# A decoder layer on one core: the lists of turns, the lists of both ends and the PSUM banks replaced

**Profiler page.** One profiled execution on the slowest core, in us unless ns is written; L12 is line 12 of the kernel. 1 busy time (PEld: TensorE's weight loads), 2 busy tenths in 40 slices (PEclk: granted clock), 3 DMA queues, 4 the chain that ended last, 5 costly groups with the idle time before them and its releaser, 6 DMA issues.

```text
span 2523.3 us, 55761 instructions
## 1 busy us (share of the span) xinstructions
PE 2298.3 (91%) x20672; PEld 1916.4 (76%) x20672; DVE 1889.0 (75%) x4586; ACT 1429.9 (57%) x4586; POOL 730.9 (29%) x1069
## 2 busy tenths in 40 slices
PE   5899999999999999999999999999999999999964
PEld 4677777887778787777887777888777788777743
DVE  4677777777778877777877778787777777777753
ACT  4446566556556555656655656655656655555632
POOL 2122223322223332222332322332222332222321
PEclk8999999999999999999999999999999999999976
DMA  4012011111111111101111101112101111111111
GB/s 116 18 43 51 22 48 35 52 51 51 32 37 37 49 51 51 42 28 43 43 52 51 43 27 51 35 51 51 51 21 48 35 51 51 51 33 29 35 34 42
DMA packets 267473, 109.94 MB, mean 44 GB/s; under 512 B 215235, under 2 KB 248259, under 8 KB 267203
## 3 DMA queue, kind: packets, MB, share of 16 engines
q1 hardware_dynamic: 258498, 89.61, 14.3%
q10 hardware_dynamic: 8704, 16.78, 1.8%
HBM read 89.57 MB, written 16.78 MB: 42 GB/s over the span
## 4 chain that ended last, share of the span: by engine, by line
PE 70%; DVE 12%; ACT 9%; POOL 3%; issue 2%; SPq 2%; DMA 1%; POOLq 0%; DVEq 0%; ACTq 0%
PE ps_g L672 55%; PE ps_g L680 12%; PE ps_s L672 4%; ACT p_a L1025 2%; ACT p_all L1025 2%; DVE x_tok L1368 2%; DVE ln_stat_a L1275 2%; ACT decay L1025 1%; DVE x L1381 1%; SPq L648 1%; DVE neg_max L1312 1%; POOL ln_rstd_a L1645 1%; POOL p_all L1743 1%; ACT pt_all L1214 1%; ACT x_t_hi L1025 1%
## 5 line engine op out<-in xcount | busy, mean ns | idle before, releaser
L1025 ACT ACTIVATE p_a<-ps_s,neg_max 128x128 f32<-128x128 f32 (+1 forms) x1024 | 418.4, 445 | 18.5 <-DVE neg_max L1312 18.5
L672 PE MATMUL ps_g<-x_t_hi,wqkv_hi 128*128 128x256 f32 x1024 | 314.0, 307 | 14.0 <-DVE x_t_lo L1288 13.1
L672 PE MATMUL ps_g<-x_t_lo,wqkv_hi 128*128 128x256 f32 x1024 | 299.6, 293 | 0.0
L672 PE MATMUL ps_g<-x_t_hi,wqkv_lo 128*128 128x256 f32 x1024 | 298.2, 291 | 0.0
L1743 POOL TENSOR_SCALAR p_all<-p_all,f_rec,g_bc 128x256 f32<-128x256 f32 x256 | 151.0, 601 | 378.7 <-DVE f_rec L1561 378.7
L1312 DVE TENSOR_REDUCE neg_max<-ps_s 128x2 f32<-128x256 f32 (+1 forms) x512 | 256.2, 541 | 5.5 <-PE ps_s L672 4.5
L680 PE MATMUL ps_g<-const,p_a 128*128 128x128 f32 x1536 | 222.5, 283 | 39.2 <-ACT p_t L1076 23.7
L1655 POOL TENSOR_TENSOR qk_rot<-qk_rot,const 128x512 f32<-128x512 f32 x128 | 163.5, 1277 | 284.2 <-DVE qk_rot L1298 280.9
L680 PEld LDWEIGHTS ps_g<-const,p_a 128*128 128x128 f32 x1536 | 170.8, 143 | 90.7 <-ACT p_t L1076 33.7
L1025 ACT ACTIVATION_READ_ACCUMULATOR p_a<-ps_s,neg_max 128x1 f32 x1024 | 236.6, 231 | 0.0
L672 PEld LDWEIGHTS ps_g<-x_t_hi,wqkv_hi 128*128 128x128 f32 x1024 | 209.5, 205 | 26.4 <-issue 23.9
(11 more groups left out here) (203 smaller groups left out, 6409.4 us busy)
## 6 DMA issues: line engine op xcount, KB each, us to landing
x_tok<-in_x SPq DMA_DIRECT2D x32, 512.0 KB, 3.6
ctx<-in_ctx SPq DMA_DIRECT2D x64, 256.0 KB, 3.3
p_all<-in_L_ffn_Wq SPq DMA_DIRECT2D x128, 128.0 KB, 2.5
pt_all<-in_L_ffn_Wk SPq DMA_DIRECT2D x128, 128.0 KB, 2.9
y_out<-in_L_ffn_Wv SPq DMA_DIRECT2D x128, 128.0 KB, 3.1
out<-y_out ACTq DMA_DIRECT2D x32, 512.0 KB, 2.8
x<-in_L_attn_Wqkv SPq DMA_DIRECT2D x2, 512.0 KB, 9.9
p_all<-in_L_attn_Wqkv SPq DMA_DIRECT2D x1, 512.0 KB, 6.4
```

The costliest lines, as they stand in the source:

```text
L672: return nc.tensor.matmul(o, l, r, start=first, stop=last)
L1025: return nc.scalar.activation(o, i, f, **kw)
```

**Starting point.**

| | us |
|---|---|
| median of 3 runs | 2527.97 (2527.48 to 2528.05) |
| profiled execution | 2524.98 |
| its span, first to last instruction | 2523.3 |
| PE busy | 2298.3 (91%) |
| DVE busy | 1889.0 (75%) |
| ACT busy | 1429.9 (57%) |
| POOL busy | 730.9 (29%) |
| mean granted TensorE clock | 0.953 |

**Task.**

```python
x = _layernorm(x + _L0_attn_ref(x, L0_attn_Wqkv, L0_attn_Wout), axis=-1)
x = _layernorm(x + _L0_xattn_ref(x, ctx_1024, ctx_1024, ...), axis=-1)
x = _layernorm(x + _L0_ffn_ref(x, L0_ffn_Wq, L0_ffn_bq, ...), axis=-1)
```

```python
dist = jax.nn.softmax(jnp.mean(x @ Wr + br, axis=1), axis=-1)
top_vals, top_idx = jax.lax.top_k(dist, K)
...
scores = jnp.einsum('bksd,bktd->bkst', Qk, Kk) / jnp.sqrt(jnp.float32(dh))
attn = jax.nn.softmax(scores, axis=-1)
```

**Patch.** All strings in `FILL`, `ORDER` and `DRAIN`, for all five engines, and the table `BANKS` are replaced. No other line is touched: each engine gets the same instructions in the same number, and only their order between the stages, and the bank digits, differ. Two lines of one string, and the whole bank table:

```diff
 ORDER = {
     "tensor": (
-        "babbacbaabccbabbabbccabbababbabaaacbaacbbaaaabbbabbbbabbbbbbbabcbcacabbbbbcabacbccccccaaaccaccaaaacaacaaaaacca"
+        "cabaabcabbbbcbaabcbcbbbbbbaaaabbaababaaaabbbbaabbabbbbcbbbccbcbcabaabbbbbccbbacccaacccaacaccaccacacaaaaaaccac"
...
 BANKS = {
-    "a_row": "0", "att": "0203", "c": "0210", "ctx": "21", "cum": "2", "decay": "20", "fatt": "21", "fs": "3113",
-    "fturn": "3213", "g": "3", "gate": "0", "gate_t": "0", "h": "1303", "k": "0", "logit": "3", "m_col": "0",
-    "out": "10", "q": "2", "qk": "2102", "turn": "1302102202301203", "v": "13", "vf": "1", "wo": "13", "x": "32",
-    "x1": "10", "x2": "03",
+    "a_row": "2", "att": "0000", "c": "2012", "ctx": "22", "cum": "0", "decay": "20", "fatt": "21", "fs": "1013",
+    "fturn": "0231", "g": "3", "gate": "0", "gate_t": "0", "h": "0120", "k": "0", "logit": "1", "m_col": "0",
+    "out": "13", "q": "3", "qk": "2132", "turn": "0132012023021203", "v": "33", "vf": "2", "wo": "13", "x": "31",
+    "x1": "21", "x2": "03",
 }
```

More of the change, by code:

```diff
@@ L39 @@
-        "acaaaccaaaaaaaacaaaacaaaaaacaaaaccabacacbaaaacaaaaaaaaaaaaabaaaaaaaaaaca"
+        "aaaaaaaaaaaaaaaaaaaaaaaaaaaaaaaaaaaaaaaaaaaaaaaaaaaaaaaaaaaaaaaaaaaaaaaaaaaaaaaaaaabaaaabaaaaaaaaaaaaaaaaaaaab"
+        "aaaaabaaaaaaabababbaaabababaababbabaababababbbbbabbbaabbababbbbbabbaabbbbaaaaababaaaaaaaaaaaaaaabaaaaaaaaaaaaa"
+        "baaaaaabaaaabaaaaaaaaaabaaaaaaaabaaabaaaaaaaaabaaaaaaabaaaaaabaccbabaaaaaabbcbabaabcacabaabbaacbcacbababbababb"
+        "ababbbbbbabbbccbcabcbabbcbbabbbacacbbcaccaccacabacccaaacaacccacaaabaaaccaccacaaccaacccaaacacaccaacaaaccaaacacc"
@@ L40 @@
+        "aabacacaabacaaaaaacaaacaabacaabaaccaaaaacaaaaaaaaccbcaaaaaabaaaaaaaaaaaa"
     ),
     "scalar": (
[L42 to L45, removed]
@@ L46 @@
-        "aacaacaaaaccaaaacaaacaaaaaaaaaaccaaaaaaaaaaacaaabaaabaaacaaaabacaaaacaaa"
+        "aaaaaaaaaaaaaaaaaaaaaaaaaaaaaaaaaaaaaaaaaaaaaaaaaaaaaaaaaaaaaaaabaaaaaaaaaaaaaaaaaaaaaaaaabaaaaabaaaaaaaaaaaaa"
+        "abaabaaaaaabaaabaababaabababbabbaabbbbaabababbaabbbabbbabbabbababbbabaaabaaaabaabaababbaaabaaaaaaaaaaaaaaaaaaa"
+        "aaabaaaaabaaaaaaaaaacaaaaaaabaaaaabaaaaaabaaaaaaaaaabaaaaaaaaabbaaababaaacabacbaaacbcccbbaabbabbbabacaabbababc"
+        "cbcbbabbbaabcbcbabbcbabbbabbcbabccccbbacbbabcaacaaacccaaabcaaccacbcaacaaaacccacbaaacaaaaccccaacaaccacacaacaaaa"
@@ L53 @@
-        "cacaaacaaacaaaaaaaccacaacbaaaaaaaaaacaaacaaacaacaaaaaaaaaaaacaaaaaaaaaaa"
+        "aaaaaaaaaaaaaaaaaaaaaaaaaaaaaaaaaaaaaaaaaaaaaaaaaabaaaaabaabaaaabaaaaaaabaabaaaaabaaaaaaaaabaaaaaabaaaaaaaaaaa"
+        "aabaaaaaabaaaaaaaaaaaaaaabcaababaababbbababaababababbbabbabbababbbbbbaabaaaaaabbaaabaababaabbaaaaaaaaaaabaaaaa"
+        "aaabaaaaabaaaabaaaabaaaaaaaabaaaaabaabaaaaababaaaaaaaaaababaaaaaabaaaaaaaaacabacacacabccbababaabbcbabaababbbba"
+        "aabcbbabbaaabbbbabccbbbcbbbabaccbbccacbbcbabcacabaaccaaacbbcccaacbcaaaacacccccacaaaaaaccacccccaaaaccaaaaccaaaa"
@@ L60 @@
-        "aaacaaaacccaaacaacacaacacacacaaaaaaaacaaaabccabcaaaaaacacaaccaaaaaaaccaa"
+        "aaaaaaaaaaaaaaaaaaaaaaaaaaaaaaaaaaaaaaaaaaaaaaaaaaabaabaaaaaaaaaaaaaaaaaaaabaaaaaaaabaaaaaaaabaaaaaaabaaaaabaa"
+        "abaaabaaaababaabaaabaaaaaaabbaaabbbbaaaababbbbbaaaaabbbbbbabbaaabaabababaaaabaabbabbaababbaaaaaaaaaaaaaaaaaaab"
+        "aaaaaaaaabaaaabaaaabaaabaaaacaaaaaaaaaaaaabbaaababaaaaaaabbbaabbaaaabaaabcabaabaccaabaaabababbacbcccccaaccbaac"
+        "bcbbaaabacbabcccbbaabacabaabcababbcbaaaaccaacbbabbaaabcabbbcaccaaabcbcbbcaaacaaccaaaaaaaccacaacaacaacbaaaaaaac"
@@ L68 @@
+        "bacaccbcabbabaaabbbaccbacbcccaabccabaabaaaacaacbccaaaaacacbacbbbcbbbaabc"
     ),
@@ L96 @@
+        "aaacbbca"
     ),
@@ L129 @@
+        "bbbaaabbcaaccacbbabccbcaaacbacbccaabaccaccbbcabaacbaaaaaabaabacacbbacbccacaaaaabcabbccccabbccbbacacaacbaacabbc"
+        "abbbaacabaaaaacacbaccbccbcbccbcccbcccbcccccbbbbbcccbbbbcbccbcbccbbcccccbcccbbbcccbcbbccccccccbcccccbccbbcbcccb"
+        "ccbbbcccbcccbbccccccccccccbccccccccccbcccccccbccccccbccccbcccbccccbccc"
     ),
```

89 lines of the change are left out of this document (38 added, 51 removed).

**Forecast.** The prediction took TensorE, busy for 91% of the span, as the bound, with small waits and clock falls repeating each round. Steady rounds 0, start +1.5 and end -1.5 gave no change, 2528.0 us, range 2512 to 2541.

**After the run.** Faster: a run takes 1.0% less time than it did.

The changed kernel takes **2502.57 us** (median of 4 runs, 2501.45 to 2503.11), beside it the kernel before 2528.01 (2527.48 to 2528.29). The ratio is 0.9898, with a 95% interval of 0.9885 to 0.9910: 1.0% faster, where the prediction had no change and a range that began at 2512. The profiled execution has a span of 2500.8.

A forecast was written before the change was run, and what follows sets the result against it.

The forecast's parts named there:

- What bounds the kernel: Whole kernel: TensorE busy 91%; small waits repeat each round, and half clock follows x1 always, later waits every second round.
- step three: Steady round: normalising x2 moves into idle VectorE time and gains nothing; a bank reused sooner costs up to 0.2 at x1.
- The sum: Whole kernel: steady rounds 0, start +1.5, end -1.5, together no change, 2528.0 us.
- Steady round, one: the router: Steady round: the router moves back on VectorE, giving PE a new wait of 0.35 us for m_parts, bounds 0 and 0.6.
- Steady round, two: turn 7's bank: Attention: separate banks for turns 6 and 7 only move the 0.78 wait; gain 0 in short rounds, 0.2 in long.
- third rival: Attention: the bank was the bound, so turn 7 goes at once; 28 x 0.78 = 21.8 us faster, 2506.2; chance 0.10.
- The three waits: Second half of a steady round: PE's waits of 0.7, 0.7 and 1.1 us, no shorter than the 1.53 before.
- first rival: Steady rounds: the new m_parts wait isn't absorbed; 0.35 in each of 28 rounds, 9.8 us slower, 2537.8; chance 0.24.
- The drift: Steady rounds: they drift against clock falls 75.1 us apart, so fewer long rounds absorb added waits and the mean stays.
- second rival: Steady rounds: no second clock fall, so all rounds are short; 6.4 us faster, 2521.6; chance 0.17.
- The start: First overlaps of batches: +1.8 for x1's copy going first, +0.8 for x2's split, -0.7 for pt_all; sum +1.5.
- The end: Last batches: -3.3 for waits on v_f and pt_all, +1.3 for transposes, +0.5 for the running maximum; sum -1.5.

The follow-up runs named there:

- e5_head: The kernel before with TensorE's five groups of transposes ahead of the wait for x1 reordered, x2's first; banks and other lists as before: 2516.89 us, ratio 0.9966.
- e4_pad: The kernel before with the second transposition of the tokens issued three times instead of once, as added work in the wait for x1: 2485.53 us, ratio 0.9836.
- e9_pad_one: The kernel before with the second transposition of the tokens issued twice instead of once: 2487.24 us, ratio 0.9847.
- e7_pad_turn7: e4_pad with turn 7 of the attention in bank 0 instead of 2, as in the changed kernel: 2489.66 us, ratio 0.9849.
- e12_change_turn7: The changed kernel with turn 7 of the attention put back in bank 2, as turn 6: 2501.76 us, ratio 0.9897.
- e11_pad_spread: e4_pad with the feed-forward's second scores and second softmax transposition moved ahead of the attention's product, on TensorE alone: 2526.64 us, ratio 0.9996.

**Why the prediction was wrong, by its steps.**

**What bounds the kernel.** Right in its rows, wrong in what it made of them. It saw that TensorE falls to half clock behind x1 in every round and in about every second round once more. It priced the second fall (a long round less a short one) and treated the first as fixed: "Right after the wait for x1, TensorE runs at 1.2 GHz (a granted clock of 0.51) in both". **This is the step that failed.** I didn't ask whether the change leaves the 2.16 in one piece. The orders showed that x2's transposition moves to the head of the five groups, and step three priced that as "A PE bank is reused one step sooner there, which costs up to 0.2 at x1". It costs 0.4 (PE starts on x1 at 4.72 instead of 4.34 behind the last projection), and it removes 27 falls of 1.36. `e5_head` shows that this one move is enough for them; `e4_pad` and `e9_pad_one` show it without any move. What keeps the changed kernel free of the 12 later falls too is the part that no run isolates.

**The sum.** The forecast misses the measured 2502.6 by 25.4, and even that is less than the miss of its largest term: -36.4 in the rounds was partly hidden by 13.9 at the two ends, where the forecast had 0.

**Steady round, one: the router.** Right in kind and size. The wait for m_parts is there in all rounds:

```profile
1204.47 0.50 PE L672 MATMUL ps_g<-m_parts,minus_pick 128*128 128x256 f32 x2 [0.26 <-DVE m_parts L1428]
```

0.26 where 0.35 was forecast.

**Steady round, two: turn 7's bank.** Right, against the third rival and against the rule on bubbles of the Trainium skill (Perfetto Trace Analysis, Optimization Strategy) that stood beside it. The third rival's 2506.2 is the number nearest to the measured 2502.6, and by luck: the bank gave nothing in `e7_pad_turn7` and `e12_change_turn7`. The changed kernel's PE in this region, the places of the earlier trace rows, and VectorE's copy, that of the earlier trace rows:

```profile
1238.74 0.55 PE L680 MATMUL ps_g<-const,p_a 128*128 128x128 f32 x3 [0.31 <-ACT p_t L1076]
1240.83 0.41 PE L680 MATMUL ps_g<-const,r_wide 128*128 128x128 f32 x2 [1.10 <-issue]
```

```profile
1240.18 0.55 DVE L1341 COPY p_t<-ps_g 128x384 f32<-128x384 f32 x1
```

The three waits were forecast at 0.7, 0.7 and 1.1 and are 0.5 to 1.2, 0.31 and 1.10; the last ends when VectorE's copy of turn 7 does, at 1240.73. The trace calls its releaser "issue", but nothing else ends there. PE is idle for 4.7 to 4.8 us in a short round, where it was 4.1; in the mean of all 27 rounds it is 5.1 and was 4.1. Of idle time alone the change would be slower, as the first rival had it. `e4_pad` measures by how much: a round without falls is 73.13 in the order of before and 73.3 to 73.4 in the changed one, 0.2 to 0.25 more.

**The drift.** The argument that the mean stays at 75.1 while falls occur was sound, and `e11_pad_spread` and `e5_head` show it at work: means of 75.09 and 74.82 with 19 and 21 later falls, at different sums of waits. It holds only while most rounds have a fall: with 8 of them `e9_pad_one` has 73.70. It rested on the falls at x1, which mark the step. With these gone there was no step to hold to.

**The second rival**, no second fall, had 0.17 and 2521.6. It was on the right track with a sixth of the gain, 6.4 us: it took all rounds as short ones, but a short round still had a fall in it. With both kinds gone it is 28 x (75.07 - 73.74) = 37.2.

**The start.** Forecast +1.5, bounds -1 and +4; measured +8.4. The step named is there and has the right size: the copy of x1 ahead of both x_t_hi was to cost 1.8, and PE's time line of the changed kernel has a wait that was not there before:

```profile
84.44 1.11 PE L680 MATMUL ps_g<-const,x 128*128 128x128 f32 x4 [1.63 <-DVE x_t_lo L1288]
```

What was missing are the swaps that I had called too small. In the same overlap PE waits 3.37 instead of 1.86 for VectorE's last p_t copy, the second sequence's x1 comes 5.1 later, and the third's another 3.3. In the first 160 us the clock is at half for 30.7 us, where it was 23.9. No run separates these parts.

**The end.** Forecast -1.5, bounds -4 and +1.5; measured +5.5. In the last sequence the waits for v_f and pt_all of the earlier trace rows are gone as forecast, and its feed-forward takes 55.8 instead of 58.7. But the last round with attention, priced at +0.5 and the 1.3 of the transposes ahead of its projections, takes 7.7 more: 84.6 from x1 to x1 instead of 76.9. Two of its waits are 3.10 for POOL's normalised softmax (0.40 in the kernel before, at 2379.05) and 4.35 for x1 (2.03 in the earlier trace rows; forecast 3.3):

```profile
2345.18 1.11 PE L680 MATMUL ps_g<-const,p_all 128*128 128x128 f32 x4 [3.10 <-POOL p_all L1743]
...
2382.54 1.33 PE L680 MATMUL ps_g<-const,x 128*128 128x128 f32 x5 [4.35 <-DVE x L1381]
```

**The range** was too narrow because the ends were bounded by single edits, and because a full loss of both kinds of falls wasn't among the cases.

**What to carry to other kernels.**

When one engine is over 90% busy and its granted clock is below 1 in a steady loop, price the falls before the waits: count them, find the idle stretch ahead of each, and ask of a change first whether it splits, fills or joins that stretch. Splitting a wait, or filling it with work that nobody needs, can be worth more than shortening it. Work laid into the wait is also the test that says how much is to be had. Steady part, start and end of a schedule are separate: take the gain from one and keep the others.
